# Two rows of the batch in one pair matmul, and one-hots compared with chunk numbers held in memory

**Profile.** How to read it: one execution, slowest core, us unless ns; L and a number is a source line. 1 busy time by engine, 2 the same in 40 slices (tenths; PEclk the granted TensorE clock), 3 DMA queues, 4 the chain that set the end, 5 groups by cost and what they waited for, 6 DMA issues and landing times.

```text
span 387.2 us, 15034 instructions
## 1 busy us (share of the span) xinstructions
PE 350.2 (90%) x6304; PEld 325.7 (84%) x6304; DVE 269.8 (70%) x1041; ACT 228.0 (59%) x494; POOL 276.8 (71%) x285
## 2 busy tenths in 40 slices
PE   0859759999899999999899999999999999999488
PEld 0858649998799989998799989998899989998377
DVE  1999985894579837894579827893679737981631
ACT  2478273755658465755657465855768375753623
POOL 5788877777778777777777777777777777774240
PEclk9998998999999999999999999999999999999889
DMA  8977353244232533224232532224131521221000
GB/s 253 375 227 246 86 165 83 63 122 134 58 78 56 166 84 83 52 78 136 56 80 60 166 83 80 51 73 139 51 86 51 154 60 50 59 59 44 5 14 2
DMA packets 20491, 38.39 MB, mean 99 GB/s; under 512 B 7048, under 2 KB 9288, under 8 KB 20424
## 3 DMA queue, kind: packets, MB, share of 16 engines
q0 software_dynamic: 8864, 17.37, 17.0%
q1 hardware_dynamic: 9472, 17.14, 13.9%
q10 hardware_dynamic: 2088, 2.92, 2.7%
HBM read 36.53 MB, written 0.01 MB: 94 GB/s over the span
## 4 chain that ended last, share of the span: by engine, by line
PE 66%; POOL 18%; issue 7%; DMA 4%; DVE 3%; ACTq 1%; ACT 0%; DVEq 0%
PE fill_ps L470 19%; POOL rows L431 18%; PE fill_ps L471 18%; PE pair_ps L486 10%; PE mlp_ps L498 7%; PE fill_ps L453 5%; PE mlp_ps L518 4%; DVE work L370 3%; DMA rows<-tbl_d,ids_sb 3%; ACTq L332 1%; PE mlp_ps L535 1%; DMA ids_sb<-ids_d 1%; PE fill_ps L509 1%; PE fill_ps L527 0%; PE mlp_ps L527 0%
## 5 line engine op out<-in xcount | busy, mean ns | idle before, releaser
L431 POOL DMA_INDIRECT rows<-tbl_d,ids_sb x264 | 269.4, 1020 | 83.3 <-issue 78.3
L470 PE MATMUL fill_ps<-one_hot,table_hi 128*128 128x256 f32 x760 | 191.8, 292 | 17.6 <-DVE one_hot L723 17.0
L723 DVE TENSOR_SCALAR one_hot<-hot_ids 128x256 fp32r<-128x256 f32 x760 | 182.4, 303 | 32.2 <-PE fill_ps L471 20.9
L471 PE MATMUL fill_ps<-one_hot,table_lo 128*128 128x256 f32 x760 | 187.1, 286 | 0.0
L470 PEld LDWEIGHTS fill_ps<-one_hot,table_hi 128*128 128x128 f32 x760 | 147.8, 194 | 19.3 <-issue 16.2
L471 PEld LDWEIGHTS fill_ps<-one_hot,table_lo 128*128 128x128 f32 x760 | 148.2, 195 | 0.2
L370 ACT COPY work<-pair_ps 26x112 f32<-26x112 f32 (+1 forms) x300 | 71.2, 237 | 60.5 <-PE pair_ps L486 57.3
L370 DVE COPY work<-pair_ps 26x112 f32<-26x112 f32 x212 | 54.8, 258 | 62.4 <-PE pair_ps L486 59.8
L598 ACT COPY et<-fill_ps 128x512 f32<-128x512 f32 (+1 forms) x72 | 76.5, 1192 | 2.6 <-PE fill_ps L453 2.1
L610 ACT COPY et<-fill_ps 128x512 f32<-128x512 f32 (+1 forms) x44 | 50.2, 1185 | 41.7 <-PE fill_ps L471 41.3
L486 PEld LDWEIGHTS pair_ps<-et 128*26 128x26 f32 x4096 | 45.0, 104 | 22.3 <-issue 13.6
(11 more groups left out here) (32 smaller groups left out, 62.6 us busy)
## 6 DMA issues: line engine op xcount, KB each, us to landing
hot_ids<-ids_hot_d SPq DMA_DIRECT2D x34, 256.0 KB, 3.7
rows<-tbl_d,ids_sb POOLq DMA_INDIRECT x264, 3.4
work<-tbl_d SPq DMA_DIRECT2D x5, 640.0 KB, 4.3
work<-tbl_d SPq DMA_DIRECT2D x4, 512.0 KB, 7.7
hot_ids<-ids_hot_d ACTq DMA_DIRECT2D x6, 256.0 KB, 8.9
w_sb<-w_d ACTq DMA_DIRECT2D x5, 256.0 KB
w_sb<-tbl_d SPq DMA_DIRECT2D x1, 640.0 KB, 4.0
w_sb<-tbl_d SPq DMA_DIRECT2D x1, 512.0 KB, 12.6
```

The costliest lines, as they stand in the source:

```text
L431: nc.gpsimd.indirect_dma_start(out=rows[:, t, c, :], out_offset=None, in_=tables[f], in_offset=bass.IndirectOffsetOnAxis(ap=ids_sb[:, tile ...
L470: nc.tensor.matmul(to, table_hi[:, CHUNK_AT[k] + c, :], hot, start=(c == 0), stop=False)
L471: last = nc.tensor.matmul(to, table_lo[:, CHUNK_AT[k] + c, :], hot, start=False, stop=(c == CHUNKS_OF[k] - 1))
L723: last = nc.vector.tensor_scalar(one_hot[:, (first + c - c0) % ONE_HOT_RING, :], ids, float(c), None, ALU.is_equal)
```

**Timings so far.**

| | before |
|---|---|
| median of 3 runs | 390.12 us |
| profiled execution | 388.99 us, span 387.2 us |
| TensorE matmuls (PE) | 350.2 us busy, 90% |
| TensorE weight loads (PEld) | 325.7 us, 84% |
| VectorE (DVE) | 269.8 us, 70% |
| ScalarE (ACT) | 228.0 us, 59% |
| GpSimd (POOL) | 276.8 us, 71% |

**Task.**

```python
# ids (2048, 27); tbl_f (1000 ... 125000, 128); dense_ctx (2048, 16), all float32
e = stack([tbl_f[ids[:, f]] for f in range(27)], axis=1)     # (2048, 27, 128)
x = einsum('bfd,bgd->bfg', e, e)
z = x[:, TRIL_I, TRIL_J]                                      # 351 pairs, k=-1
h = concatenate([z, dense_ctx], axis=1)
h = maximum(h @ W_top1 + b_top1, 0.0)                         # 367 -> 512
h = maximum(h @ W_top2 + b_top2, 0.0)                         # 512 -> 256
y = h @ W_top3                                                # 256 -> 1
```

**Patch.** Each pair matmul takes two neighbouring batch rows: the weights are the first 26 features of row one, the 6 spare columns to its stride of 32, and the first 26 of row two (58 columns); the moving side is features 1 to 26 of both rows (52 columns). Of the four blocks of 26x26 that come out, the two on the diagonal are used. `et` gets a stride of 32 for each row, with its spare columns set to zero once by VectorE. There are two halves of 64 output partitions in place of four strips. A pairs step now fills both PSUM banks, so it waits until the step before it is moved away; the very last one uses two banks of the fill ring. The moves are still one copy for each strip and quarter, with a stride of two on the output, and are shared evenly between VectorE and ScalarE in most steps. The one-hot compare reads the chunk's number from a column in memory in place of a constant in the instruction. The ring of ids has 5 slots in place of 6, and `y_row` lies in `work`.

```diff
-IDS_RING = 6
+IDS_RING = 5
+ROWS_A_BANK = BANK_ROWS // 2
...
     if g == LAST:
-        shares = {"dve": (STRIPS, STRIPS, 0, STRIPS - 1), "act": (0, 0, STRIPS, 1)}
+        shares = {"dve": (STRIPS, STRIPS - 1, 2, 2), "act": (0, 1, 2, 2)}
     else:
-        shares = {"dve": (2, 2, 0, 2), "act": (2, 2, STRIPS, 2)}
+        shares = {"dve": (2, 2, 2, 2), "act": (2, 2, 2, 2)}
...
+        chunk_number = sb("chunk_number", [P, MAX_CHUNKS])
-        et = sb("et", [P, COLS, FEATURES])
+        et = sb("et", [P, COLS, STRIP])
...
+        def pair_psum(g, bank):
+            return fill_all[:, 2:4, :] if (g, bank) == (LAST, PAIR_BANKS - 1) else pair_ps[:, :, :]
...
             for s in strips:
-                frm = pair_ps[bank % 2][STRIP * s:STRIP * s + PAIR_COLS, 0:BANK_ROWS * PAIR_COLS].rearrange(
-                    "p (r g) -> p g r", r=BANK_ROWS)
-                at = bank // TILE_BANKS * P + s * STRIP + bank % TILE_BANKS * BANK_ROWS
+                frm = pair_psum(g, bank)[STRIP * s:STRIP * s + PAIR_COLS, :, 0:BANK_ROWS * PAIR_COLS].rearrange(
+                    "p b (r t g) -> p t g b r", t=2, g=PAIR_COLS)[:, s % 2]
+                at = bank // TILE_BANKS * P + s // 2 * 2 * STRIP + bank % TILE_BANKS * STRIP + s % 2
                 for q in range(STRIPS):
-                    last = copy(pair_cols[STRIP * q:STRIP * q + PAIR_COLS, place(q + 1)[1]:, at:at + BANK_ROWS],
-                                frm[:, q::STRIPS, :])
+                    last = copy(pair_cols[STRIP * q:STRIP * q + PAIR_COLS, place(q + 1)[1]:, at:at + STRIP - 1:2].rearrange(
+                        "p g (b r) -> p g b r", b=2), frm[:, q::STRIPS, :, :])
...
-                wait_moved(pe, BANK[step] - 1)
+                wait_moved(pe, BANK[step] - (1 if (g, bank) == (LAST, PAIR_BANKS - 1) else 0))
+                if (g, bank) == (LAST, PAIR_BANKS - 1):
+                    pe.wait_ge(fill_moved, len(FILL))
                 for r in range(BANK_ROWS):
-                    for s in range(STRIPS):
-                        row = t * P + s * STRIP + bank % TILE_BANKS * BANK_ROWS + r
-                        last = nc.tensor.matmul(
-                            pair_ps[bank % 2][32 * s:32 * s + PAIR_COLS, r * PAIR_COLS:(r + 1) * PAIR_COLS],
-                            et[:, row, 0:FEATURES - 1], et[:, row, 1:FEATURES], start=True, stop=True)
+                    for half in range(2):
+
+                        row = t * P + 2 * half * STRIP + bank % TILE_BANKS * STRIP + 2 * r
+                        to = pair_psum(g, bank)[2 * STRIP * half:2 * STRIP * half + STRIP + PAIR_COLS, r // ROWS_A_BANK,
+                                                r % ROWS_A_BANK * 2 * PAIR_COLS:(r % ROWS_A_BANK + 1) * 2 * PAIR_COLS]
+                        two = et[:, row:row + 2, :].rearrange("p r f -> p (r f)")[:, 0:STRIP + PAIR_COLS]
+                        last = nc.tensor.matmul(to, two, et[:, row:row + 2, 1:FEATURES], start=True, stop=True)
                 last.then_inc(pair_full, 1)
...
         def _(dve):
+            nc.vector.memset(et[:, :, FEATURES:].rearrange("p r f -> p f r"), 0.0).then_inc(pad_ok, 1)
...
+            for c in range(MAX_CHUNKS):
+                nc.vector.memset(chunk_number[:, c:c + 1], float(c)).then_inc(first_row_ok, 1)
+            dve.wait_ge(first_row_ok, 1 + MAX_CHUNKS)
...
                         last = nc.vector.tensor_scalar(one_hot[:, (first + c - c0) % ONE_HOT_RING, :], ids,
-                                                       float(c), None, ALU.is_equal)
+                                                       chunk_number[:, c:c + 1], None, ALU.is_equal)
```

More of the change, by code:

```diff
@@ L265, in build @@
         b1_sb, b2_sb, w3_sb = vectors[:, 0:K2], vectors[:, K2:K2 + M2], vectors[:, K2 + M2:K2 + 2 * M2]
-        y_row = sb("y_row", [1, COLS])
-        work = sb("work", [P, max(SLOTS + K2 + M2, (RAW_SLOTS - 1) * MAX_CHUNKS * DIM // COLS), COLS])
+        work = sb("work", [P, max(SLOTS + K2 + M2 + 1, (RAW_SLOTS - 1) * MAX_CHUNKS * DIM // COLS), COLS])
         pair_cols = work[:, 0:SLOTS, :]
@@ L272, in build @@
         work_flat = work[:, :, :].rearrange("p a b -> p (a b)")
+        y_row = work[0:1, SLOTS + K2 + M2, :]
         raw = [work_flat[:, s * MAX_CHUNKS * DIM:(s + 1) * MAX_CHUNKS * DIM] for s in range(RAW_SLOTS - 1)]
         raw.append(w1_sb[:, :, :].rearrange("p a b -> p (a b)"))
-        fill_ps = [ctx.enter_context(nc.psum_tensor(f"fill_ps{i}", [P, 512], F32)) for i in range(FILL_RING)]
-        pair_ps = [ctx.enter_context(nc.psum_tensor(f"pair_ps{i}", [P, 512], F32)) for i in range(2)]
+        fill_all = ctx.enter_context(nc.psum_tensor("fill_ps", [P, FILL_RING, 512], F32))
+        fill_ps = [fill_all[:, i, :] for i in range(FILL_RING)]
+        pair_ps = ctx.enter_context(nc.psum_tensor("pair_ps", [P, 2, 512], F32))
         mlp_ps = [ctx.enter_context(nc.psum_tensor(f"mlp_ps{i}", [P, 512], F32)) for i in range(2)]
         y_ps = [mlp_ps[0][STRIP * t:STRIP * t + 1, COLS:COLS + P] for t in range(GROUP_TILES)]
-        y_last_ps = [pair_ps[t][0:1, 0:P] for t in range(GROUP_TILES)]
+        y_last_ps = [pair_ps[0:1, t, 0:P] for t in range(GROUP_TILES)]
         first_ids_in = sem("first_ids_in")
@@ L292, in build @@
         ident_ok = sem("ident_ok")
+        pad_ok = sem("pad_ok")
         first_row_ok = sem("first_row_ok")
@@ L547, in _ @@
             pe.wait_ge(ident_ok, 2)
+            pe.wait_ge(pad_ok, 1)
             for step in STEPS:
@@ L688, in _ @@
         def _(dve):
+            nc.vector.memset(et[:, :, FEATURES:].rearrange("p r f -> p f r"), 0.0).then_inc(pad_ok, 1)
             dve.wait_ge(consts, len(WIDTHS))
             nc.vector.tensor_copy(first_row[:, :], first_row_int[:, :]).then_inc(first_row_ok, 1)
-            dve.wait_ge(first_row_ok, 1)
+            for c in range(MAX_CHUNKS):
+                nc.vector.memset(chunk_number[:, c:c + 1], float(c)).then_inc(first_row_ok, 1)
+            dve.wait_ge(first_row_ok, 1 + MAX_CHUNKS)
             def make_low(k):
```

**Outcome.** Run time went up by 11.7%.

The changed kernel takes 435.36 us (median of 10 runs, 431.97 to 436.69) against 389.95 us before, the median of 10 runs as well: 1.1165 times as long, 95% interval 1.1129 to 1.12, or 45 us slower.

A forecast was written before the change was run, and what follows sets the result against it. The prediction took TensorE, busy for 90% of the span, as the bound. From 389.95 us it took 4 us off for pair matmuls (half of some 8) and 0 to 1 us in the last group: 386.0 us, range 377 to 404.

The forecast's parts named there:

- the price of the compare: One-hot compare on VectorE: reading the number from memory should cost what the constant costs, under 1 ns an element.
- a slower compare: Way to a slower time, in the one-hot compares: the kernel ends near 400 us; no chance of its own.
- VectorE's slack: VectorE waits 59.8 us for pair matmuls, so 15 us more of copies and a starting memset fit.
- 15 us of additional copies: VectorE gets 8 copies of 0.26 us more in each of seven groups; this fits in its waits.
- The pair matmuls: Main term, on TensorE: 1.4 us a bank instead of 1.65, some 8 us less in all; half taken, 4 us.
- price per record: Pair matmuls before: 49 in the chain take 0.63 us, 12.9 ns each, 1.65 us for a bank of 128.
- price per streamed column: From the MLP's matmuls, 0.84 ns a column; 52 columns are 44 ns, 22 ns for each of two side by side.
- The way to a slower time: Pair matmuls: weight load and stream of one half don't overlap; bank about 2.9 us, kernel near 425 us; no own chance.
- The last group: Last bank's moves on VectorE save about 1 us, single-buffer waits give some back: 0 to -1 us.

**Why the prediction was wrong.**

It forecast 386 us (377 to 404) and the kernel takes 435.36 us against 389.95, 1.1165 times as long. The main cause is the compare that makes the one-hots: with the chunk's number read from memory it keeps VectorE busy for 236.4 us instead of 182.4 for 760 one-hots. With the constant alone put back the kernel took 399.77 us; with the number alone put into the kernel before it took 415.13 us. With a constant VectorE took on average 240 ns of busy time for a one-hot (182.4 us for 760) and TensorE 240 ns for its two matmuls of 0.12 us, so the two were level; at 311 ns (236.4 us for 760) VectorE sets the pace of every long run of steps that use one-hots.

**The step that failed: the price of the compare.** The prediction said that a compare with a number from memory costs what one with a constant costs, since the subtraction with such a number took 499 ns for 512 elements, under 1 ns an element like the 304 ns for 256. A fixed part doesn't show in such a quotient of two lengths. The same subtraction stood in the trace of the kernel before at the compare's own length, and was not read:

```profile
L708 DVE TENSOR_SCALAR hot_ids<-hot_ids,first_row 128x256 f32<-128x256 int32 x20 | 7.0, 382 | 0.0
```

That is 382 ns for 128x256 against the compare's 303 ns. It converts from int32, so it was no proof, but it pointed at some 80 ns, and 760 times 80 ns is 60 us on an engine that kept level with TensorE in those steps. Measured, one compare lasts 59 ns longer at 256 columns (332 against 273 ns at the shortest) and 61 ns longer at 128, where each one-hot was made by two compares of half the length. The prediction did name a slower compare as a way to 400 us, but gave it no price of its own and kept it out of the sum; by itself it took the kernel to 415.13 us.

**VectorE's slack.** The prediction counted 59.8 us in which VectorE waited for pair matmuls as room. With 54 us more of compares and 12.5 us more of copies (67.3 us on the page after, 54.8 before) VectorE is busy for 339.4 us, 69.6 us more; its idle time gave up 24.1 us of that, and the span grew by 45.5. Its waits for pair matmuls fell only to 47.4 us, and 21.9 us of these lie behind 330 us, at the end of the kernel. The time in which it waited for a place in the ring of one-hots, 20.9 us, went to 1.7 us. That the 15 us of additional copies "fit" held nearly for the kernel with constants, where giving them back to ScalarE brought 2 us (4 by the ratios), and failed beside the slow compare, where it brought 14.6 us (435.36 to 420.74 us).

**The pair matmuls.** The prediction took 1.4 us a bank of 64 rows from the streamed columns, or as now if weight loads set the pace. Measured are 1.84 us (64 records, 28.8 ns each) against 1.66 to 1.74 us: 0.1 to 0.2 us longer, and over the 28 banks ahead of the last group 53.0 us against 49.4, where 4 us less were forecast for the kernel. Its price per record before, 12.9 ns, came from 49 records of the chain, while the timeline has 61 in the same place with a break of 0.22 us behind them. A bank without a break took 1.23 us for 128 records, 9.6 ns each, so the breaks made up some 0.5 us of a bank. That the prediction's 1.65 us for a bank is near the measured time is luck. The pace within a bank grew threefold, from 9.6 to 28.8 ns a record, and the missing breaks gave most of it back. Its price per streamed column was already too low for the kernel before: 26 columns of 0.84 ns, shared by four strips, are 5.5 ns a record, not 9.6. Seen from one strip, a record followed the last every 38 ns (4 x 9.6) before; from one half it is 58 ns (2 x 28.8) after. That is 1.5 times as long for 58/26 = 2.2 times the weights' columns and twice the streamed ones, with two side by side in place of four. Which of these sets it no run here separates. The Trainium skill, in "TensorE: Matmul & The Clock Gate", section "LDWEIGHTS (loading the stationary operand)", has a weight load take its columns/1.2 ns, which gives as an estimate 22 ns for 26 columns and 48 ns for 58. Both are shorter than the measured distances of 38 and 58 ns, so the trace doesn't contradict it, and no run here shows a load's time by itself. The way to a slower time that the prediction named, a bank of 2.9 us and 425 us in all, came near the measured time, but by a mechanism that isn't what happened: the bank took 1.84 us. That number is no merit of the prediction.

**The last group.** 0 to -1 us was forecast. With constants and everything else of the change, what follows the last layer 1 ahead of it took 398.2 - 356.7 = 41.5 us against 387.2 - 349.7 = 37.5 us. With a single pair buffer TensorE waits for bank 0's moves and then for bank 1's, and in the changed kernel the two banks behind these waits, of 3.1 and 2.8 us, ran at about half the clock, the level of 1.2 GHz. The busy times of these two stretches, with the granted clock third from the end:

```profile
402.60:406.00 3.40, 3.40 (x65) 3.34 (x66) 0.00 (x0) 0.00 (x0) 0.00 (x0) 0.53 0.02 5
409.40:412.80 3.40, 3.40 (x72) 3.40 (x74) 0.00 (x0) 0.00 (x0) 3.21 (x7) 0.53 0.04 6
```

The first of these banks takes 3.3 us to what follows it and the second 3.2 us, instead of 1.84. The kernel before had a granted clock of 0.50 in its last bank, and 95 records took 1.33 us there, 14 ns each.

**The sum.** 35.6 us go with the number in the compare: 25.5 us as measured alone, and 10 us because VectorE then has no room for the copies that the change also gives it. About 10 us are left of the rest of the change. 4 us of them lie in the last group, with 5.5 us of waits for the single buffer (8.7 us in the whole kernel) and the slower clock behind them. The longer banks are 3.8 us over the 28 ahead of it (53.2 us with constants against 49.4), of which 1.5 us is one bank near the start that ran at half the clock behind a wait of 3.2 us. 4.5 us lie between the first and the second layer 1 (49.8 against 45.3 us), where TensorE's granted clock was 0.97 instead of 1.00 and it waited 2.7 us for gathered rows instead of 0.9. These shares overlap, and no run took them apart, nor the ring of ids of 5 slots, the stride of 32 and the clearing of the spare columns, which all came with the pairs.

**What to carry to other kernels.**

Read the price of an instruction's new form from a row of the same length, and never from time per element: here 60 ns of fixed cost on 760 short instructions were worth more than everything else in the diff. Where two engines are level in a stage, an engine busy for 70% of the span can be without slack in that stage; count as free only the waits that lie in it. When two changes load the same engine, measure them apart and together, as the second may cost nothing until the first has used up the room.

**What the runs showed of the hardware.**

- VectorE's compare with a number from memory (one per partition) against a constant: 332 ns instead of 273 ns for 128x256, 267 ns instead of 206 ns for 128x128, float32 from SBUF to SBUF. It is a fixed 59 to 61 ns; 128 further columns cost 67 ns with the constant and 65 ns with the number, 0.5 ns an element in both. The Trainium skill, in "VectorE: DVE Perf Modes", section "The perf-mode tier table (the rule you actually need)", puts such float32 instructions at twice the plain rate, with 1227 ns for 2,048 elements, 0.6 ns each with the fixed part; the trace agrees, and shows that a number from memory doesn't take that rate away.
- Halving the length of the compares with constants (1520 of 160 ns in place of 760 of 240 ns) cost 24 us of kernel time, 413.73 against 389.60 us. The Trainium skill, in "VectorE: DVE Perf Modes", section "The TRN2 errata — SBUF-src ops pay a fixed extra latency per instruction", has one large tile pay a fixed latency once and many small ones pay it each time; this agrees.
- The trace's idle time understates what TensorE loses in short waits: from one half table to the next (280.49 to 282.46 us) ten matmuls worth 1.2 us took 1.97 us, and it shows 0.51 us of idle for the 0.77 us lost; the first matmul behind the wait lasts 0.39 instead of 0.28 us. Summed over the changed kernel, its waits for one-hots are 36.7 us against 17.0 before, 20 us more, while putting the constant back gives 35.6 us.
- Small matmuls of float32 with their own weights each, side by side on the array: four strips of 26 weight and 26 streamed columns came every 9.6 ns a record (128 in 1.23 us), two halves of 58 and 52 columns every 28.8 ns (64 in 1.84 us). A product of one row's features thus took 19 ns alone and 29 ns when two rows shared a matmul, where nothing else broke the series.
- In the kernel before, nearly every series of 128 such records has one or two breaks, mostly of 0.2 to 0.3 us, 13.3 us over the 28 banks ahead of the last group; in series of 64 there are none. The cause is left open.
- ScalarE's copies into `et` became faster, not slower, with a row stride of 32 elements in place of 27: 1140 ns for 128x512 with the constants back, against 1277 ns before, the mean of 64 each. No run changed the stride alone.
